# Layer 0 and attention scores in split fp32r halves, and two buffers of new values, in a two-layer attention kernel

## The chip, the cores and the metric

The kernel runs on one core of a Trainium2 chip. The metric is the device time of one execution in microseconds; for a kernel, the median of its runs. Five engines with queues of their own work side by side: TensorE multiplies (its weight loads are shown apart, as PEld), VectorE (DVE) and ScalarE (ACT) do elementwise work and take results out of PSUM, GpSimd (POOL) does elementwise work on SBUF and issues gathers, and SP issues transfers. They meet at semaphores: `wait_ge(sem, n)` holds a queue until the semaphore has reached n.

## The reference

The input x is 64 batches of 32 rows of 512 values. Layer 0 makes from x a conditioned copy y and adds to x a dense layer and a mixture of eight low-rank experts of y; layer 1 is attention over a paged cache and a feed-forward layer.

```python
# layer 0
y = (einsum(gelu(einsum(x masked, W_sess[session]) + b), W2) + b2) * tmask
q, k = y @ Wq.T, y @ Wk.T                     # eight experts, 32 values each
w = softmax((q * k).sum(-1) / sqrt(32))       # one weight per expert
x = x + y @ W.T + b + sum_e w[e] * (y @ A[e].T) @ Bm[e].T
# layer 1
q, k, v = x @ Wq.T, x @ Wk.T, x @ Wv.T        # 32 query heads, 8 key heads of 128
q, k = rope(rmsnorm(q)), rope(rmsnorm(k))
p = softmax(mask(q @ [cached k, k].T / sqrt(128)))   # 512 cached and 32 new keys
o = (p @ [cached v, v]) @ Wo.T
x = x + routed_sign_ffn(o)
```

## The kernel before

Six functions run one after the other, each in a block with one program per engine: `tables`, `sessions` and `layer0` for layer 0, then `projections`, `attention` and `output_ffn`. Up to the projections the 2048 rows are 16 tiles of 128; attention takes the 64 batches one by one.

An operand in split halves is a pair: the high half is the value rounded to fp32r by a ScalarE copy, the low half is what VectorE's subtraction leaves. `split3` (line 46) multiplies such pairs in three fp32r matmuls, high by high, high by low and low by high. An f32 matmul appears in the trace as two instructions, an fp32r one as one. Before the change the projections and the output product use `split3`; `sessions`, `layer0` and `attention` multiply in f32.

`sessions` computes y, transposed, into `yT`. Per tile TensorE does two products of 512 columns (line 307) and sixteen of 64 (line 320), ScalarE the gelu, VectorE the selected weights `wcur` (line 352), the bias (362) and the mask (366). GpSimd gathers the session weights and then computes cosines for all tiles (lines 246 to 295).

`layer0` copies a tile of `yT` to `yt` (ScalarE, line 542) and multiplies it by the routing weights (`psQK`, 512 columns in four chunks, line 515), by the expert inputs (`psA`, 128 columns, 518) and by the dense weights (`psR`, 512 columns, 524). VectorE and ScalarE make the expert weights, TensorE transposes them (526) and multiplies by `bm` (530) into the same `psR`; the result plus x plus bias is stored, transposed (509) and split into `xThi` and `xTlo` for the projections. GpSimd makes the rotary tables meanwhile.

`attention` runs an order written out by hand, in steps l of one key head each, eight to a batch, in groups of 32. In step l TensorE issues the scores of head l + 5 (line 1067, 544 columns as 288 and 256), the four transposes of the probabilities of head l + 2 (1085) and the products of head l (1100); every fourth step also transposes the new keys' share of four heads (`psN`, 1080) and adds the new values (`vnew`, 1107). VectorE takes the scaled and masked minimum of a score (1202), normalises (1211, 1215), copies outputs (1229) and makes masks (1187). ScalarE takes exponentials (1132) and copies transposed probabilities (1146, 1142). `psN` lies in unused columns of the second score buffer. SP loads a batch's key pages, new keys and queries into one of two buffers (968 to 980), waiting at line 970 until the scores that read the buffer are done, and the new values into a single buffer (989) once the batch ahead has used it. GpSimd gathers the value pages (1035).

Of the kernel before, what the change touches and what calls it, by code (L numbers as in the profile page):

```python
# [8 lines left out]
F32 = mybir.dt.float32  # L9
# [43 lines left out]
def tables(nc, t, d):  # L53

    with ExitStack() as ctx:
# [36 lines left out]
        def _(sp):  # L92
# [13 lines left out]
            for dst, src in ((t["b2"], d["b2"]), (t["freq"], d["freq"]), (t["qw"], d["qw"]), (t["kw"], d["kw"]),  # L106
                             (t["bias0"], d["b0"])):
                everywhere(dst, src).then_inc(t["small_in"], 16)
# [94 lines left out]
def sessions(nc, t, d):  # L203

    with ExitStack() as ctx:
# [16 lines left out]
        ypre = sb("ypre", [P, DC, BT, S])  # L222
# [14 lines left out]
        yT_ready = sem("s_yT_ready")  # L237
        angle_ready = sem("s_angle_ready")
# [3 lines left out]
        block = ctx.enter_context(nc.Block())  # L242

# [10 lines left out]
        @block.sync  # L254
        def _(sp):
            def load(tile, u):
                if not below(tile, 2):
                    sp.wait_ge(hid_mm, tile - 1)
                sp.dma_start(xt[u][:], d["x"][bass.ds(tile * P, P), :]).then_inc(x_in[u], 16)

            for u in range(2):
                load(u, u)
            sp.dma_start(t["w0"][:], d["w0"]).then_inc(t["weights_in"], 16)
            sp.dma_start(t["wqk"][:, :, 0, :], d["wq0"]).then_inc(t["weights_in"], 16)
            sp.dma_start(t["wqk"][:, :, 1, :], d["wk0"]).then_inc(t["weights_in"], 16)
            sp.dma_start(t["wa"][:], d["wa"]).then_inc(t["weights_in"], 16)
            sp.dma_start(t["bm"][:], d["bm"]).then_inc(t["weights_in"], 16)
# [64 lines left out]
        def _(act):  # L332
# [8 lines left out]

            act.wait_ge(bias_ready, 2)
            pairs(act, body)

        @block.vector
        def _(dve):
# [10 lines left out]
            def body(tile, u, turn):  # L357
# [4 lines left out]
                nc.vector.tensor_tensor(ypre[:], psY[u][:],  # L362
# [3 lines left out]
                nc.vector.tensor_tensor(t["yT"][:, :, bass.ds(tile * P, P)].rearrange("p c (b s) -> p c b s", s=S), ypre[:],  # L366
                                        t["tmask"][:, :, bass.ds(tile * BT, BT)].unsqueeze(3)
                                        .to_broadcast([P, DC, BT, S]), ALU.mult).then_inc(yT_ready, 1)
                dve.wait_ge(yT_ready, tile + 1)

# [27 lines left out]
            pairs(dve, body)  # L398


def layer0(nc, t, d):


    with ExitStack() as ctx:
# [9 lines left out]
        xt = [sb(f"xt{i}", [P, D]) for i in range(2)]  # L414
        x1 = [sb(f"x1_{i}", [P, D]) for i in range(2)]
        yt = [sb(f"yt{i}", [P, DC, P]) for i in range(2)]
# [9 lines left out]
        whT = sb("whT", [P, P])  # L426
# [9 lines left out]
        yt_ready = sem("l0_yt_ready")  # L436
# [10 lines left out]
        whT_ready = sem("l0_whT_ready")  # L447
# [12 lines left out]
        def _(sp):  # L460
# [11 lines left out]
            for u in range(2):  # L472
                load(u, u)
            for w in range(2):
# [7 lines left out]
        def _(pool):  # L482
# [10 lines left out]
            for w, ca, sa in ((t["qw"], t["cosq"], t["sinq"]), (t["kw"], t["cosk"], t["sink"])):  # L493
                w1 = w[:, 0:half].unsqueeze(1).to_broadcast([P, NT, half])
                w2 = w[:, half:HD].unsqueeze(1).to_broadcast([P, NT, half])
                then(nc.gpsimd.tensor_tensor(ca[:, :, 0:half], t["cos"][:], w1, ALU.mult))
                then(nc.gpsimd.tensor_tensor(ca[:, :, half:HD], t["cos"][:], w2, ALU.mult))
                then(nc.gpsimd.tensor_tensor(sa[:, :, half:HD], t["sin"][:], w1, ALU.mult))
                then(nc.gpsimd.tensor_tensor(t["part"][:], t["sin"][:], w2, ALU.mult))
                then(nc.gpsimd.tensor_scalar(sa[:, :, 0:half], t["part"][:], -1.0, None, ALU.mult))  # L500

        @block.tensor
        def _(pe):
# [8 lines left out]
            def body(tile, u, turn):  # L512
                pe.wait_ge(yt_ready, tile + 1)
                for c in range(DC):
                    pe.matmul(psQK[:].rearrange("p a n -> p (a n)"), yt[u][:, c, :],
                              t["wqk"][:, c, :, :].rearrange("p a n -> p (a n)"), start=(c == 0), stop=(c == DC - 1))
                for c in range(DC):
                    mm = pe.matmul(psA[:].rearrange("p e r -> p (e r)"), yt[u][:, c, :], t["wa"][:, c, :],
                                   start=(c == 0), stop=(c == DC - 1))
                mm.then_inc(qk_mm, 1)  # L520
                if not below(tile, 2):
                    pe.wait_ge(x1_ready, tile - 1)
                for c in range(DC):
                    pe.matmul(psR[u][:], yt[u][:, c, :], t["w0"][:, c, :], start=(c == 0), stop=False)
                pe.wait_ge(wh_ready, tile + 1)
                pe.transpose(psT[:], wh[:].rearrange("p e r -> p (e r)"), t["ident"][:]).then_inc(whT_mm, 1)
                if not below(tile, 1):
                    x1_transposes(tile - 1, 1 - u)
                pe.wait_ge(whT_ready, tile + 1)
                pe.matmul(psR[u][:], whT[:], t["bm"][:], start=False, stop=True).then_inc(sum_mm, 1)  # L530

            pe.wait_ge(t["weights_in"], 16 * 5)
            pairs(pe, body)
# [3 lines left out]
        def _(act):  # L537
            def tile_sources(tile, u):

                if not below(tile, 2):  # L540
                    act.wait_ge(sum_mm, tile - 1)
                nc.scalar.activation(yt[u][:], t["yT"][:, :, bass.ds(tile * P, P)], ACT.Copy).then_inc(yt_ready, 1)

# [3 lines left out]

            def body(tile, u, turn):
                act.wait_ge(qk_mm, tile + 1)
                nc.scalar.activation(kk[:], psQK[:, 1, :], ACT.Copy, scale=1.0 / math.sqrt(DK)).then_inc(kk_ready, 1)  # L550
                if not among_last(tile, 1):
                    tile_sources(tile + 1, 1 - u)
                act.wait_ge(negm_ready, tile + 1)
                nc.scalar.activation(ex[:], sc[:], ACT.Exp, bias=negm[:, 0:1], accum_out=tot[:, 0:1]).then_inc(ex_ready, 1)
                act.wait_ge(whT_mm, tile + 1)
                nc.scalar.activation(whT[:], psT[:], ACT.Copy).then_inc(whT_ready, 1)
                if not below(tile, 1):
                    high(tile - 1)

            tile_sources(0, 0)  # L560
# [3 lines left out]
            pairs(act, body)  # L564
            high(NT - 1)

        @block.vector
        def _(dve):
# [6 lines left out]
            def residual(tile, u, turn):  # L575
# [5 lines left out]
                nc.vector.tensor_tensor(x1[u][:], xt[u][:], t["bias0"][:], ALU.add).then_inc(xb_ready, 1)  # L581

            def body(tile, u, turn):
# [5 lines left out]
                nc.vector.tensor_reduce(negm[:], sc[:], AX.X, ALU.max, negate=True).then_inc(negm_ready, 1)  # L589
                dve.wait_ge(ex_ready, tile + 1)  # L590
# [6 lines left out]
                residual(tile, u, turn)  # L597
                if not below(tile, 1):
                    low(tile - 1)
                dve.wait_ge(xb_ready, tile + 1)  # L600
                dve.wait_ge(sum_mm, tile + 1)
                nc.vector.tensor_tensor(x1[u][:], psR[u][:], x1[u][:], ALU.add).then_inc(x1_ready, 1)

            pairs(dve, body)
            low(NT - 1)
# [273 lines left out]
def attention(nc, t, d):  # L879
# [11 lines left out]
    W = L + S  # L891
    BANK = 512
    CUT = NPB // 2 * PSIZE
    FIRST = BANK + CUT - W
    with ExitStack() as ctx:
# [12 lines left out]
        vnew = sb("vnew", [P, HK // G4, G4, HD])  # L908
# [12 lines left out]
        psN = psS[1][:, BANK + CUT:BANK + CUT + ROWS]  # L921
        psT = [ps(f"psTp{i}", [P, L]) for i in range(2)]
        psO = [ps(f"psO{i}", [P, G4, ROWS]) for i in range(2)]
# [4 lines left out]
        vnew_in = sem("a_vnew_in")  # L928
        zeroed = sem("a_zeroed")
        rows_ready = sem("a_rows_ready")  # L930
        mask_ready = sem("a_mask_ready")
        s_mm = sem("a_s_mm")
# [17 lines left out]

        def groups(eng, body):
# [7 lines left out]
        def _(sp):  # L959
            pages = [sp.alloc_register(f"page{k}") for k in range(NPP)]  # L960
            used = sp.alloc_register("used")
            sp.reg_mov(used, 0)

            def batch(g, j, early=False):
# [15 lines left out]
                sp.dma_start(qst[i][:], d["qT"][bass.ds(b, 1), :, :].rearrange("a p n -> (a p) n")).then_inc(q_in[i], 16)  # L980

            def new_values(g, j):

                b = g * BT + j
                if not zero(b):
                    sp.wait_ge(pv_mm, b * NH)
                src = d["vn"].rearrange("(b s) (q h n) -> h b s q n", s=S, q=HK // G4, h=G4)
                for h in range(G4):
                    sp.dma_start(vnew[h * S:(h + 1) * S, :, h, :],
                                 src[h, bass.ds(b, 1), :, :, :].rearrange("a s q n -> (a s) q n")).then_inc(vnew_in, 16)  # L990
# [3 lines left out]
            sp.wait_ge(zeroed, 1)  # L994
# [22 lines left out]
        def _(pool):  # L1017
            nc.gpsimd.memset(vnew[:], 0.0).then_inc(zeroed, 1)
# [3 lines left out]
            def values(g, j, early=False):  # L1022
# [7 lines left out]
                pool.wait_ge(zeroed, 1)  # L1030
# [22 lines left out]
        def _(pe):  # L1053
            def scores(g, l):
# [4 lines left out]
                if l % G4 == G4 - 1 and not zero(m, G4):  # L1059
                    pe.wait_ge(pTn_ready, g * QUADS + l // G4)  # L1060
                if h == 0:
                    turn = g * (BT // 2) + l // NH // 2 + 1
                    pe.wait_ge(q_in[i], 16 * turn)
                    pe.wait_ge(k_in[i], 16 * NPB * turn)
                for cols, some in ((slice(FIRST, BANK), slice(0, NPB - NPB // 2)),
                                   (slice(BANK, BANK + CUT), slice(NPB - NPB // 2, NPB))):
                    mm = pe.matmul(psS[l % 2][:, cols].rearrange("p (k n) -> p k n", n=PSIZE),  # L1067
                                   qst[i][:, h * ROWS:(h + 1) * ROWS], kst[i][:, some, h, :], start=True, stop=True)
                mm.then_inc(s_mm, 1)

            def transposes(g, l, last=False):

                m = g * STEPS + l
                pe.wait_ge(p_ready, m + 1)
                if l % G4 == G4 - 1:

                    pe.wait_ge(s_ready, m + 1 if last and l == STEPS - 1 else m + 3)
                    pe.wait_ge(pn_ready, g * QUADS + l // G4 + 1)
                    first = l % NH - G4 + 1
                    pe.transpose(psN, pn_sb[:, first:first + G4, :].rearrange("p h s -> p (h s)"),  # L1080
                                 t["ident"][:]).then_inc(pTn_mm, 1)
                if not zero(m, 2):
# [708 lines left out]
```

## Time and profile before

| | |
|---|---|
| median of three runs | 2637.14 us (2635.72 to 2640.85) |
| the profiled execution | 2629.62 us, span 2627.8 us |
| TensorE busy | 2529.9 us, 96% of the span |
| weight loads busy | 2141.9 us, 82% |
| VectorE, ScalarE, GpSimd busy | 1309.8, 1331.6, 756.3 us (50%, 51%, 29%) |
| granted TensorE clock, mean | 0.989 |
| moved by DMA | 484.73 MB, mean 184 GB/s |

Busy shares are means over stages with different limits. A matmul's recorded length holds the way through the array, which the next one overlaps; what one costs in a row of them is the distance from its start to the next start.

### The profile page before, as it was taken

What the parts mean: (1) busy time and instruction counts of PE and PEld (TensorE: products, weight loads), DVE (VectorE), ACT (ScalarE), POOL (GpSimd) and SP (SyncE); (2) the same over time, 40 slices, a digit from 0 to 9 for tenths busy, and PEclk for the clock granted to TensorE, in tenths of its full rate; (3) what the DMA queues carried; (4) which work ended last, traced back from release to release, by engine and by line L of the source; (5) the groups of instructions that cost most, each with busy time, mean ns of one, the idle gap of its engine ahead of it and who ended that gap; (6) DMA issues with size and microseconds to landing.
All of it is one profiled execution on the core that took longest, in us unless ns stands there. A gap on an engine that the chain in (4) does not pass through costs nothing. (4 is left out here: it accounts for less than half of the span.)

```text
span 2627.8 us, 52317 instructions
## 1 busy us (share of the span) xinstructions
PE 2529.9 (96%) x15058; PEld 2141.9 (82%) x15058; DVE 1309.8 (50%) x3681; ACT 1331.6 (51%) x3856; POOL 756.3 (29%) x726
## 2 busy tenths in 40 slices
PE   6999999999998899999999999999999998999998
PEld 4555877778887798999999999999999887888886
DVE  5434555555540355555555555655565556333332
ACT  2223666666651455555565555656566555333331
POOL 5501777767770111121112112211221110101011
PEclk9999999999999999999999999999999999999998
DMA  3211333333333588888888888888888885232330
GB/s 118 83 56 56 96 95 95 112 93 95 96 117 134 182 276 267 271 271 276 270 275 272 279 271 272 270 277 276 274 277 268 280 302 184 89 111 96 103 104 36
DMA packets 366700, 484.73 MB, mean 184 GB/s; under 512 B 35584, under 2 KB 274432, under 8 KB 363952
## 3 DMA queue, kind: packets, MB, share of 16 engines
q1 hardware_dynamic: 310832, 315.66, 38.4%
q0 software_dynamic: 37376, 134.76, 14.7%
q10 hardware_dynamic: 18432, 33.56, 3.4%
q8 instruction: 32, 0.52, 0.1%
q14 instruction: 28, 0.23, 0.0%
HBM read 391.57 MB, written 92.27 MB: 184 GB/s over the span
## 5 line engine op out<-in xcount | busy, mean ns | idle before, releaser
L1067 PE MATMUL psS<-kst,qst 128*128 128x288 f32 (+1 forms) x2048 | 556.9, 395 | 11.6 <-DMA qst<-qT_dram 8.9
L1100 PE MATMUL psO<-pT,vst 128*128 128x128 f32 x4096 | 540.7, 275 | 0.0
L1215 DVE TENSOR_SCALAR p_sb<-p_sb,rtot 128x512 f32<-128x512 f32 x512 | 264.4, 516 | 533.6 <-PE psS L1067 531.3
L1146 ACT ACTIVATE pT<-psTp 128x512 f32<-128x512 f32 x512 | 305.6, 597 | 398.8 <-PE psTp L1085 380.5
L1100 PEld LDWEIGHTS psO<-pT,vst 128*128 128x128 f32 x4096 | 497.5, 192 | 0.0
L1132 ACT ACTIVATE p_sb<-p_sb,negm 128x544 f32<-128x544 f32 x512 | 383.1, 748 | 101.6 <-DVE negm L1202 73.3
L1067 PEld LDWEIGHTS psS<-kst,qst 128*128 128x128 f32 x2048 | 352.1, 192 | 67.5 <-DMA qst<-qT_dram 8.0
L1202 DVE CUSTOM_DVE_ANT_0 p_sb<-psS,mask 128x544 f32<-128x544 f32 x512 | 365.8, 715 | 6.4 <-PE psS L1067 6.4
L48 PE MATMUL psP<-whi,xThi 128*128 128x512 f32 x768 | 316.4, 412 | 12.8 <-ACT stage L833 9.1
L1085 PE MATMUL psTp<-ident,p_sb 128*128 128x128 f32 x2048 | 307.1, 273 | 0.0
L50 PE MATMUL psP<-whi,xTlo 128*128 128x512 f32 x768 | 302.7, 394 | 0.0
L49 PE MATMUL psP<-wlo,xThi 128*128 128x512 f32 x768 | 301.7, 393 | 0.0
L1085 PEld LDWEIGHTS psTp<-ident,p_sb 128*128 128x128 f32 x2048 | 251.9, 141 | 47.9 <-issue 0.2
L1035 POOL DMA_INDIRECT vst<-v_dram,rows x252 | 249.1, 988 | 109.9 <-issue 61.1
L1027 POOL COPY rows<-vrows 128x4 int32 (+1 forms) x63 | 11.7, 186 | 902.9 <-PE psO L1107 902.9
L789 ACT ACTIVATE squares<-psP 128x128 f32<-128x128 f32 x640 | 167.9, 277 | 190.0 <-PE psP L50 190.0
L714 POOL TENSOR_TENSOR straight<-straight,crossed 128x512 f32<-128x512 f32 x160 | 209.2, 1308 | 138.6 <-DVE crossed L856 138.6
L48 PE MATMUL psW<-wohi,oThi 128*128 128x512 f32 x512 | 206.2, 403 | 8.9 <-DVE wolo L1592 8.9
L50 PE MATMUL psW<-wohi,oTlo 128*128 128x512 f32 x512 | 200.9, 392 | 0.0
L49 PE MATMUL psW<-wolo,oThi 128*128 128x512 f32 x512 | 200.7, 392 | 0.0
L1524 ACT ACTIVATE oThi<-raw 128x256 fp32r<-128x256 f32 x256 | 85.5, 405 | 187.5 <-PE psW L50 135.7
L48 PEld LDWEIGHTS psP<-whi,xThi 128*128 128x128 f32 x768 | 145.5, 189 | 39.0 <-ACT stage L833 9.5
(183 smaller groups left out, 3325.4 us busy)
## 6 DMA issues: line engine op xcount, KB each, us to landing
kst<-kT_dram SPq DMA_DIRECT2D x1024, 128.0 KB
qT_dram<-stage SPq DMA_DIRECT2D x128, 256.0 KB, 2.3
qst<-qT_dram SPq DMA_DIRECT2D x64, 512.0 KB
oT_dram<-oT ACTq DMA_DIRECT2D x128, 256.0 KB, 3.2
raw<-oT_dram SPq DMA_DIRECT2D x32, 1024.0 KB, 6.5
wraw<-wqkv_dram SPq DMA_DIRECT2D x12, 1024.0 KB, 5.1
kTn_dram<-stage SPq DMA_DIRECT2D x32, 256.0 KB, 2.3
vn_dram<-stage SPq DMA_DIRECT2D x32, 256.0 KB, 2.0
```

The source lines that it names most:

```text
L48: pe.matmul(out, lhs[0], rhs[0], start=start, stop=False)
L49: pe.matmul(out, lhs[0], rhs[1], start=False, stop=False)
L50: return pe.matmul(out, lhs[1], rhs[0], start=False, stop=stop)
L714: nc.gpsimd.tensor_tensor(straight[u % 2][:], straight[u % 2][:], crossed[u % 2][:], ALU.add)\
L1035: nc.gpsimd.indirect_dma_start(vst[i][:, c, :], None, d["v"], bass.IndirectOffsetOnAxis(rows[i][:, c:c + 1], 0)).then_inc(v_in[i], 16)
L1067: mm = pe.matmul(psS[l % 2][:, cols].rearrange("p (k n) -> p k n", n=PSIZE), qst[i][:, h * ROWS:(h + 1) * ROWS], kst[i][:, some, h, :], st ...
L1085: mm = pe.transpose(psT[l % 2][:, c * P:(c + 1) * P], p_sb[:, l % NH, c * P:(c + 1) * P], t["ident"][:])
L1100: mm = pe.matmul(out[:, l % G4, :], vst[i][:, c, h * HD:(h + 1) * HD], pT[l % 4][:, c * P:(c + 1) * P], start=(l % G4 == 0 and c == 0), st ...
L1132: nc.scalar.activation(p_sb[:, h, :], p_sb[:, h, :], ACT.Exp, bias=negm[:, h:h + 1], scale=-1.0, accum_out=tot[:, h:h + 1]).then_inc(e_rea ...
L1146: nc.scalar.activation(pT[l % 4][:], psT[l % 2][:], ACT.Copy).then_inc(pT_ready, 1)
L1202: nc.vector.tensor_tensor_reduce(out=p_sb[:, h, :], in0=psS[l % 2][:, FIRST:FIRST + W], in1=mask[i][:], scale=-SCALE, scalar=BIG, op0=ALU. ...
L1215: nc.vector.tensor_scalar(p_sb[:, h, 0:L], p_sb[:, h, 0:L], rtot[:, h:h + 1], None, ALU.mult)\
```

## The change

`bias0` is loaded in `layer0` instead of `tables`. In `sessions` VectorE writes the biased value straight into `yT` and masks it there; ScalarE and VectorE, now with their tile loops written out, also split the routing and dense weights and `bm` into halves, one of nine parts a tile, and the first two tiles of y. In `layer0` routing, dense and expert products use `split3`, the loop over tiles is written out on TensorE, and the transposition and expert product lag one tile, the transposition of the result two; `sin`, `cos` and the raw `bm` lie in parts of the tables, which GpSimd fills in another order. In `attention` the heads with l % 4 != 0 use `split3`; the key halves have three slots, the query halves two sets. `psN` moves into the first transpose buffer and is written after the head's own four transposes. Queries are loaded ahead of the key pages, and a key buffer is released by the low halves and the unsplit scores. `vnew` has two buffers.

```diff
 # sessions, ScalarE (VectorE's loop subtracts in the same way, one tile later)
-            pairs(act, body)
+            for tile in range(NT):
+                body(tile, tile % 2, tile // 2)
+                if tile == 3:
+                    act.wait_ge(t["weights_in"], 16 * 5)
+                if 3 <= tile < 3 + PARTS:
+                    raw, hi, _ = weight_part(tile - 3)
+                    nc.scalar.activation(hi, raw, ACT.Copy).then_inc(whigh, 1)
+                if 2 <= tile < 4:
+                    high(tile - 2)
...
 # layer0, TensorE
+            def routes(tile):
+                if tile >= 2:
+                    pe.wait_ge(ylo_ready, tile - 1)
+                if tile >= 1:
+                    pe.wait_ge(prod_ready, tile)
                 for c in range(DC):
-                    pe.matmul(psQK[:].rearrange("p a n -> p (a n)"), yt[u][:, c, :],
-                              t["wqk"][:, c, :, :].rearrange("p a n -> p (a n)"), start=(c == 0), stop=(c == DC - 1))
+                    split3(pe, psQK[:].rearrange("p a n -> p (a n)"), y_parts(tile, c), weight_parts(1, c),
+                           c == 0, c == DC - 1)
...
+            for tile in range(NT):
+                routes(tile)
+                if tile >= 1:
+                    route_transpose(tile - 1)
+                if tile >= 2:
+                    x1_transposes(tile - 2, tile % 2)
+                dense(tile)
+                if tile >= 1:
+                    experts(tile - 1)
...
 # attention, SP
                 if not early:
                     sp.reg_add(used, used, NH)
-                    sp.wait_ge(zeroed, 1)
-                    sp.wait_ge(s_mm, used)
+                    sp.wait_ge(zeroed, 2)
+                    sp.wait_ge(s_mm, direct)
+                    sp.wait_ge(low_ready, used)
+                    sp.reg_add(direct, direct, NH)
+                sp.dma_start(qst[i][:], d["qT"][bass.ds(b, 1), :, :].rearrange("a p n -> (a p) n")).then_inc(q_in[i], 16)
...
-                if not zero(b):
-                    sp.wait_ge(pv_mm, b * NH)
+                if not zero(b, 2):
+                    sp.wait_ge(pv_mm, b * NH - NH)
...
 # attention, TensorE, scores (the wait for pTn_ready is gone)
+                if split(l):
+                    pe.wait_ge(low_ready, m + 1)
...
+                    if split(l):
+                        q, row = h // G4, slice((h % G4 - 1) * ROWS, h % G4 * ROWS)
+                        part = slice(some.start * PSIZE, some.stop * PSIZE)
+                        mm = split3(pe, psS[l % 2][:, cols], (qhi[i][:, q, row], qlo[i][:, q, row]),
+                                    (khi[:, slot(l), part], klo[:, slot(l), part]), True, True)
+                    else:
...
 # attention, ScalarE: high(g, l + AHEAD + TURNED) ends each step
+            def high(g, l):
+
+                m, i, h = g * STEPS + l, l // NH % 2, l % NH
+                turn = g * (BT // 2) + l // NH // 2 + 1
+                if split(l):
+                    if h == 1:
+                        act.wait_ge(k_in[i], 16 * NPB * turn)
+                    if not zero(m, NH // 2 + 1):
+                        act.wait_ge(s_mm, g * STEPS + slot_used(l) + 1)
+                    nc.scalar.activation(khi[:, slot(l), :].rearrange("p (k n) -> p k n", n=PSIZE), kst[i][:, :, h, :],
+                                         ACT.Copy).then_inc(high_ready, 1)
+                else:
...
+                    nc.scalar.activation(qhi[i][:, h // G4, :], qst[i][:, (h + 1) * ROWS:(h + G4) * ROWS], ACT.Copy)\
+                        .then_inc(high_ready, 1)
...
 # attention, VectorE: a step is now norm, scores_done, low, least
+                    if ahead and not ends:
+                        scores_done(g, l + AHEAD)
+                        low(g, l + AHEAD + 1)
                     if ahead:
                         least(g, l + AHEAD)
```

## Rows read from the trace of the kernel before

**Rows 1.** Windows by stage: us, engines' busy us, clock, DMA share, GB/s.
```profile
84.00:240.00 156.00, 153.35 (x494) 78.15 (x495) 62.37 (x143) 38.56 (x99) 25.01 (x10) 0.98 0.20 66
...
883.00:2183.00 1300.00, 1287.36 (x9344) 1178.11 (x9344) 757.25 (x2366) 771.43 (x1664) 258.85 (x313) 1.00 0.84 271
```

**Rows 2.** Waits, whole span: total us, times, longest us.
```profile
PE psO L1107 <- DMA vnew<-vn_dram: 8.3, 10, 1.7
```

**Rows 3.** Timeline of TensorE in attention: start us, us, engine, line, operation.
```profile
1502.61 0.27 PE L1080 MATMUL psS<-ident,pn_sb 128*128 128x128 f32 x1
...
1504.05 1.08 PE L1067 MATMUL psS<-kst,qst 128*128 128x288 f32 x4
...
1504.97 0.60 PE L1085 MATMUL psTp<-ident,p_sb 128*128 128x128 f32 x4
...
1506.30 1.08 PE L1067 MATMUL psS<-kst,qst 128*128 128x288 f32 x4
...
1512.61 0.27 PE L1080 MATMUL psS<-ident,pn_sb 128*128 128x128 f32 x1
```

**Rows 4.** Timeline of TensorE in the projections.
```profile
501.24 0.40 PE L50 MATMUL psP<-whi,xTlo 128*128 128x512 f32 x1
...
501.47 0.40 PE L48 MATMUL psP<-whi,xThi 128*128 128x512 f32 x1
```

**Rows 5.** Timeline of TensorE in layer 0.
```profile
201.18 3.60 PE L515 MATMUL psQK<-wqk,yt 128*128 128x512 f32 x8
...
204.61 1.05 PE L518 MATMUL psA<-wa,yt 128*128 128x128 f32 x8
...
205.50 3.60 PE L524 MATMUL psR<-w,yt 128*128 128x512 f32 x8
...
210.54 1.02 PE L515 MATMUL psQK<-wqk,yt 128*128 128x512 f32 x2
```

**Rows 6.** Groups by form: shapes, count, busy us, mean ns, idle before.
```profile
L542 ACT ACTIVATE yt<-yT 128x512 f32 x12 | 7.5, 621 | 0.0
...
L1600 DVE TENSOR_TENSOR oTlo<-raw,oThi 128x256 fp32r<-128x256 f32 x256 | 91.1, 418 | 124.6 <-ACT oThi L1524 124.6
...
L1592 DVE TENSOR_TENSOR wolo<-wo_first,wohi 128x2048 fp32r<-128x2048 f32 x4 | 9.0, 2285 | 0.4 <-ACT wohi L1513 0.4
```

**Rows 7.** Timeline of VectorE in attention.
```profile
1505.17 0.70 DVE L1215 TENSOR_SCALAR p_sb<-p_sb,rtot 128x512 f32<-128x512 f32 x1 [1.08 <-PE psS L1067]
...
1507.82 0.72 DVE L1202 CUSTOM_DVE_ANT_0 p_sb<-psS,mask 128x544 f32<-128x544 f32 x1
...
1508.46 0.16 DVE L1211 RECIPROCAL rtot<-tot 128x1 f32<-128x1 f32 x1
...
1510.56 0.49 DVE L1215 TENSOR_SCALAR p_sb<-p_sb,rtot 128x512 f32<-128x512 f32 x1 [1.94 <-PE psS L1067]
...
1511.81 0.68 DVE L1229 COPY oT<-psO 128x512 f32<-128x512 f32 x1
```

**Rows 8.** Waits of SP's queue, whole span.
```profile
SPq L970 <- PE psS L1067: 127.6, 60, 2.9
```

**Rows 9.** Timeline of all engines in sessions.
```profile
34.74 0.94 POOL L278 DMA_INDIRECT wsel<-w_sess_dram,wrows  x1 [0.30 <-DMA wsel<-w_sess_dram,wrows]
...
35.27 0.43 DVE L352 TENSOR_TENSOR wcur<-wsel,seen 128x256 f32 x1 [0.60 <-PE psH L307]
...
38.33 1.90 PE L320 MATMUL psY<-w,hid 128*128 128x64 f32 x16
...
41.83 1.89 PE L320 MATMUL psY<-w,hid 128*128 128x64 f32 x16
...
59.55 2.35 POOL L295 TENSOR_TENSOR cos<-cosk,cos 128x1024 f32<-128x1024 f32 x1
...
59.74 2.45 DVE L352 TENSOR_TENSOR wcur<-wsel,seen 128x256 f32 x1 [0.25 <-DVE yT L366]
```

**Rows 10.** One line's instructions: shortest/median/longest ns, first and last start.
```profile
L842 DVE TENSOR_TENSOR wlo<-wraw,whi x48: 677/684/1795, 243.4 to 785.4; 128x512 fp32r<-128x512 f32 x48
```

More of the change, by code:

```diff
@@ L520, in body, with route_transpose, dense @@
                 mm.then_inc(qk_mm, 1)
-                if not below(tile, 2):
+            def route_transpose(tile):
+                pe.wait_ge(wh_ready, tile + 1)
+                if tile >= 1:
+                    pe.wait_ge(whT_low, tile)
+                pe.transpose(psT[:], wh[:].rearrange("p e r -> p (e r)"), t["ident"][:]).then_inc(whT_mm, 1)
+            def dense(tile):
+                if tile >= 2:
                     pe.wait_ge(x1_ready, tile - 1)
                 for c in range(DC):
-                    pe.matmul(psR[u][:], yt[u][:, c, :], t["w0"][:, c, :], start=(c == 0), stop=False)
@@ L525, in body @@
[L525 to L530, printed above, removed]
-            pe.wait_ge(t["weights_in"], 16 * 5)
-            pairs(pe, body)
+                    split3(pe, psR[tile % 2][:], y_parts(tile, c), weight_parts(0, c), c == 0, False)
@@ L534, in _ @@
+            route_transpose(NT - 1)
+            x1_transposes(NT - 2, 0)
+            experts(NT - 1)
             x1_transposes(NT - 1, 1)
@@ L537, in _ @@
         def _(act):
[L538 to L542, printed above, removed]
             def high(tile):
@@ L546, in high, with routed @@
                 nc.scalar.activation(t["xThi"][:, :, bass.ds(tile * P, P)], psX[:], ACT.Copy).then_inc(hi_ready, 1)
+            def routed(tile):
+                act.wait_ge(whT_mm, tile + 1)
+                if not below(tile, 1):
+                    act.wait_ge(sum_mm, tile)
+                nc.scalar.activation(whT_hi[:], psT[:], ACT.Copy).then_inc(whT_high, 1)
             def body(tile, u, turn):
@@ L597, in body @@
                 residual(tile, u, turn)
+                if not below(tile, 2):
+                    low(tile - 2)
                 if not below(tile, 1):
[L599 to L602, printed above, removed]
+                    result(tile - 1, 1 - u)
             pairs(dve, body)
+            routed(NT - 1)
+            low(NT - 2)
+            result(NT - 1, 1)
             low(NT - 1)
@@ L949, in zero, with split, slot, slot_used @@
             return isinstance(x, int) and x < n
+        def split(l):
+            return l % G4 != 0
+        def slot(l):
+            return (l % NH - l % NH // G4 - 1) % SLOTS
+        def slot_used(l):
+            gone = [n for n in range(l - 1, l - NH, -1) if split(n)]
+            return gone[SLOTS - 1]
         def groups(eng, body):
@@ L1120, in group @@
                     if l + TURNED < STEPS or not last:
-                        transposes(g, l + TURNED, last)
+                        transposes(g, l + TURNED)
                     products(g, l)
@@ L1164, in group @@
                         send(g, l // G4 - 1)
+                    if l + AHEAD + TURNED < STEPS or not last:
+                        high(g, l + AHEAD + TURNED)
             def send(g, q):
```

243 lines of the change are left out of this document (166 added, 77 removed).

## The prediction

> **What bounds the kernel now.** I read the windows by stage first. In attention the matmul engine is busy in 1287 of 1300 us at a granted clock of 1.00 (the 2.4 GHz level), while VectorE has 757 and ScalarE 771; layer 0 (84 to 240 us) looks the same, 153 of 156 at 0.98 [rows 1]. The waits name only one thing that TensorE itself stands for in that stage more than once or twice: new values, 8.3 us in ten waits [rows 2]. The matmul rows of attention then give the price of each step. Scores are issued at 1504.05 and the transposes at 1504.97, so one head's scores (544 columns as two halves, each in two f32 passes) take 0.92 us; transposes and products take the 1.33 us up to 1506.30; the extra transpose of the new keys' share is what 1502.61 to 1504.05 has over 1.33, 0.11; and four heads, from one transpose of the new keys' share to the next, take 1512.61 - 1502.61 = 10.00 us [rows 3]. With 512 heads that is 1280 us, almost the whole stage, so a nanosecond off the matmuls counts unless another engine's order gets in the way.
>
> **What a split pass costs.** The projections already multiply in split halves: three fp32r passes for 512 columns, issued 0.23 us apart [rows 4]. An f32 matmul of 512 columns in layer 0 is two passes; eight passes take 204.61 - 201.18 = 3.43 us, 0.429 each [rows 5]. So f32 costs 0.858 and the split form 0.69. Half an f32 pass would be 0.2145; the fp32r pass costs 0.0155 more.
>
> **Scores of three heads in four.** They lose 0.92 us and gain six passes (288 and 256 columns, three each). No row shows fp32r at these widths. Lower bound: exactly half of f32, 3 x 0.46 / 2 = 0.69 us. With the excess of 0.0155 on every pass it is 0.69 + 0.09 = 0.78; with the excess as 7% it is 0.74. Upper bound: moving columns and weights share one read, so 512 + 128 columns take 0.23, 0.36 ns each; then (288 + 128 + 256 + 128) x 0.36 x 3 = 0.86. I take 0.76, between the two nearest readings. That saves 0.16 us in 3 x 128 = 384 heads: **-61 us** (-88 to -22). The Trainium skill, "TensorE: Matmul & The Clock Gate", section "Back-to-back issue gap", gives N / 2.4 + 2.5 ns for a pass at the full clock: 216 ns at 512 columns, where this trace has 230. It differs, so the row decides; by the page the six passes would take 0.69 us, the sum would gain 86 us, not 61, and the time would be some 2529.
>
> **The halves have to be made.** ScalarE copies each split head's keys (544 columns) to fp32r and VectorE subtracts; for the unsplit head's turn they do it for the queries of three heads (384 columns). A ScalarE copy of 512 columns in SBUF takes 621 ns; in proportion 660 and 466 ns. VectorE's subtraction takes 418 ns for 256 columns and 2285 for 2048, 1.04 ns a column and 151 at the start: 718 and 551 ns [rows 6]. Per four heads ScalarE goes from 771 / 1300 x 10.0 = 5.9 us to 8.4, VectorE from 5.8 to 8.5 [rows 1]. Both stay below the new 9.52 (10.00 - 3 x 0.16), which is what hides them; uncovered they would cost 2.5 and 2.7 us per four heads. The narrow place is VectorE's order. The low half of a head stands between the wait for one score and the reduction of it, so between the end of head 5's scores and the start of head 7's it does low(6), the minimum, the output copy, reciprocal and scaling, low(7). An instruction starts 0.08 before the recorded end of the one ahead of it (the minimum takes 0.72, the next starts 0.64 later), so, with reciprocal and scaling at 0.20 and 0.40: 0.20 from score to VectorE (1504.97 to 1505.17) + 0.64 + 0.64 + 0.60 + 0.60 + 0.72 + 0.05 = 3.45 us [rows 3, 7]. TensorE's own work between the same points is two transposes and products (1.33 each), a transpose of 0.11 and scores of 0.76: 3.53. It fits by 0.08. Where a gather runs, scaling is seen at 0.70 instead of 0.49 [rows 7], and gathers run in one group of four in two: 64 x 0.13 = 8 us at most, 0 at least; I take **+5** with the transfers below.
>
> **Loosened waits, buffers, queues.** Two new-value buffers end the 8.3 us of waits [rows 2]: **-8** (0 if the transfer is late anyway). The key tile is now freed by VectorE's last low half instead of the last scores, about 1.3 us earlier in the round, and wanted by ScalarE's copy instead of the scores, about 0.6 us earlier; queries go first on SP's queue, ahead of the 17 key transfers. A batch lasts 20.0 us and SP waits 127.6 / 60 = 2.1 us of it for its release [rows 8], so its issuing needs some 18; at 19.0 us a batch it still waits about 1. DMA share goes from 0.84 to 0.88 [rows 1]. ScalarE now holds exponentials behind its wait for keys; cover is what SP has left. The start has one subtraction more before each of the first heads: **+2** (0 to 4). The transpose of the new keys' share moves behind the head's four, same price.
>
> **Layer 0.** Per tile 18 f32 passes of 512 columns (QK, dense, experts) become 27 fp32r passes: 18 x 0.429 - 27 x 0.23 = 1.51 us of a tile of 9.36 [rows 4, 5]. Sixteen tiles: -24; the first tile is issued before the clock has risen, where both forms lose. The rest of a tile, 9.36 - 7.72 = 1.64, holds eight passes of the 128-column product (0.89) and five transposes (0.55), so some 0.2 of waiting for the transposed expert weights; the expert product now lags one tile and that wait goes (-3), but one more copy and subtraction end the stage (+1); GpSimd's tables slow VectorE's two-input work in the first tiles (+1). VectorE's work per tile, 62.4 / 16 = 3.9 us [rows 1] and 1.0 new, stays well under the new 7.7. **-25** (-28 to -19).
>
> **Sessions.** Unrolled, with nine weight parts and two low halves given to VectorE, one a tile. A tile lasts 41.83 - 38.33 = 3.50 us, set by TensorE [rows 9]. Between two output matmuls VectorE has the bias (512 columns out of PSUM, 0.68 as attention's output copy [rows 7]), the mask (as many columns) and the next weights (0.43), and gains a subtraction of 512 columns, 0.68: some 2.7 us with handoffs, covered. But for ten operations (24 us at 2.35 each, seven tiles) GpSimd computes cosines, and then a two-input operation can stand for the whole of one: 2.45 us beside a GpSimd operation of 2.35, where alone it is 0.43 [rows 9]. One such block more in a tile makes VectorE's 2.7 us 4.7, against 3.5; in all seven tiles that is 8 us. Half of them blocked: **+4** (0 to +8). The Trainium skill, "SBUF — State Buffer", section "SBUF: two separate sides", says that a VectorE operation with two SBUF inputs is locked out for the whole of a GpSimd operation that reads SBUF; the trace agrees (2.45 us), and by that rule, with every part blocked, it would be +8. The bias load leaves the first stage; the first matmul there waits for session weights, so nothing.
>
> **Sum.** -61 + 5 - 8 + 2 - 25 + 4 = -83 us. The profiled execution took 2629.6 (span 2627.8), the median is 2637.1; from the median: **2554 us**.
>
> **The rivals.**
> *Half passes.* fp32r costs half of f32 at these widths: 0.23 a head, -88 in place of -61, but the VectorE order above then lacks the cover and gives back some 5: about 2532. For: f32 passes show no excess; against: 0.23 at 512 columns [rows 4]. The Trainium skill's page on TensorE, named above, gives the same 0.69 a head; that rule has this rival's chance.
> *VectorE's order becomes the bound.* Were a low half 0.90 instead of 0.72 (strided reads of the key tile are in no row), the chain is 3.81 against 3.53, 0.28 per four heads or +36: about 2590.
> *One read for both streams.* 0.86 a head: -22 in place of -61, about 2593. For: 128 columns of weights are loaded in every pass; against: nothing but its distance.
> *The other side: GpSimd's lock in attention.* Beside GpSimd's elementwise work in the projections the same subtraction of 512 columns goes up to 1795 ns from a median of 684 [rows 10]. If its gathers did that to each low half, VectorE's 8.5 us per four heads would pass 10.0 at 1.2 us a half; slower than before, with 25 + 8 - 6 = 27 us won elsewhere, from 10.25, that is 1.3 us. At 1.5 us it is 10.85, +109 - 27: about 2719. Against: beside a gather a two-input operation took its 0.43 [rows 9], and GpSimd is busy in only 259 of 1300 us [rows 1].
> *The split doesn't pay:* if waits eat the whole gain in attention, layer 0 alone leaves some 2615.
>
> **How the numbers follow.** Chances: forecast 0.45 (2540 to 2572), half passes 0.15, VectorE's order 0.20, one read 0.11, nothing in attention 0.03, the lock 0.06. From 2520 (half passes and no stall) to 2596 leaves out less than 2 in 10. About 0.2% is what a measurement of this kernel can tell. Faster 0.92, same 0.02, slower 0.06.
>
> **What would show it.** Score passes 0.12 to 0.14 us apart; four heads in 9.5 to 9.6 us; no wait for new values; TensorE's waits for low halves under 0.1 us each; a layer 0 tile of 7.7 us; sessions longer by a few us. Wrong if TensorE waits for VectorE or ScalarE in every group of four, if low halves measure far above 0.72, or if TensorE's clock falls in attention.

## The result and the profile after

The changed kernel takes 2602.39 us (median of 4 runs, 2599.35 to 2606.86), the kernel before beside it 2636.52; the ratio is 0.9862, 95% interval 0.985 to 0.9874. That is 1.3 to 1.4% faster, clear of the spread: 34 us where 83 were predicted, and 6 us above the upper end of the range. Between the two profiled executions (spans of 2627.8 and 2601.5 us) it is 26.3 us. The windows by stage, as in [rows 1]:

```profile
89.00:222.00 133.00, 124.94 (x640) 104.70 (x640) 80.52 (x175) 36.06 (x101) 26.13 (x11) 0.98 0.25 82
862.00:2155.00 1293.00, 1248.34 (x10109) 1209.16 (x10109) 1076.66 (x2878) 997.55 (x2176) 270.51 (x313) 0.99 0.83 273
```

Layer 0 is 23 us shorter than the 156 of before in these windows. Attention lasts 1293 us in place of 1300, and TensorE is busy in only 1248 of them: it has room that it did not have. The waits of TensorE in attention (total us, times, longest us; before in [rows 2]) say for what it stands:

```profile
PE psO L1237 <- DMA vnew<-vn_dram: 34.1, 27, 2.6
PE psS L1196 <- DMA kst<-kTn_dram: 15.3, 4, 7.7
PE psS L48 <- DVE klo L1350: 2.7, 3, 0.9
```

The wait for new values that the second buffer was to end has grown from 8.3 us to 34.1. The split itself is in order: 2.7 us for low halves. Of the 15.3 us for keys 7.7 are one wait at the start of the stage, where the kernel before has one of 7.6 for queries. TensorE's timeline shows a group of four heads, and the next one with such a wait (before in [rows 3]):

```profile
1487.17 0.40 PE L48 MATMUL psS<-khi,qhi 128*128 128x288 f32 x1
1487.41 0.29 PE L49 MATMUL psS<-klo,qhi 128*128 128x288 f32 x1
1487.54 0.29 PE L50 MATMUL psS<-khi,qlo 128*128 128x288 f32 x1
1487.67 0.28 PE L48 MATMUL psS<-khi,qhi 128*128 128x256 f32 x1
...
1488.03 0.60 PE L1209 MATMUL psTp<-ident,p_sb 128*128 128x128 f32 x4
...
1496.78 0.40 PE L48 MATMUL psS<-khi,qhi 128*128 128x288 f32 x1
...
1500.31 1.06 PE L1230 MATMUL psO<-pT,vst 128*128 128x128 f32 x8
1503.99 1.13 PE L1237 MATMUL psO<-pTn,vnew 128*128 128x128 f32 x8 [2.62 <-DMA vnew<-vn_dram]
```

From 1487.17 to 1496.78 four heads take 9.61 us, against 10.00 before. Over the whole stage the median of the 128 groups is 9.62 us, but 31 groups are over 0.3 us longer than it; the groups' mean is 10.03 (before: median 10.00, mean 10.11, 11 such groups). In sum the groups stand 51.8 us above their median now and stood 13.5 above it before.

What SyncE's queue does meanwhile, and GpSimd's, in the same stretch:

```profile
1473.55 2.85 SPq L1111 DMA_DIRECT2D vnew<-vn_dram  x4
1477.74 0.36 SPq L1093 DMA_DIRECT2D qst<-qT_dram  x1
1485.34 8.33 SPq L1099 DMA_DIRECT2D kst<-kT_dram  x16
1493.85 0.33 SPq L1101 DMA_DIRECT2D kst<-kTn_dram  x1
1494.49 2.93 SPq L1111 DMA_DIRECT2D vnew<-vn_dram  x4
1497.89 0.48 SPq L1093 DMA_DIRECT2D qst<-qT_dram  x1
```

```profile
1474.56 1.31 POOL L1158 DMA_INDIRECT vst<-v_dram,rows  x1 [0.77 <-POOL rows L1150]
1476.17 0.94 POOL L1158 DMA_INDIRECT vst<-v_dram,rows  x1 [0.31 <-issue]
1477.41 0.94 POOL L1158 DMA_INDIRECT vst<-v_dram,rows  x1 [0.30 <-issue]
1478.66 0.94 POOL L1158 DMA_INDIRECT vst<-v_dram,rows  x1 [0.31 <-issue]
```

The new values issued from 1494.49 are those that TensorE stands for until 1503.99. They come last: behind the queries, a hole of 7.2 us, and 17 key transfers. The hole is two register loads, which no count of busy time holds (the address of the page table, then its 16 page numbers); one line's instructions, shortest/median/longest ns, in the kernel before and in the changed one:

```profile
L973 SPq TENSOR_LOAD <-table_dram_ptr x63: 836/2150/3819, 880.2 to 2133.4; - x63
L973 SPq TENSOR_LOAD <-table_dram x63: 1667/2099/4584, 882.0 to 2135.4; - x63
```

```profile
L1096 SPq TENSOR_LOAD <-table_dram_ptr x63: 1033/3213/4770, 859.8 to 2101.6; - x63
L1096 SPq TENSOR_LOAD <-table_dram x63: 1693/2962/5665, 861.0 to 2106.2; - x63
```

In the mean they took 2.3 + 2.3 = 4.6 us a batch and now take 3.2 + 3.0 = 6.2 (means over the stage, both sides). SyncE's waits for the key tile's release, 2.1 us a batch in [rows 8], are 32.0 us in 28 waits now: in most batches it goes straight from one to the next.

### The profile page after: what moved, and what is told of

Same layout as the page of the kernel before. It is cut to its first block and busy times, and to the rows that moved or that the text cites. A ratio compares the mean times of both kernels' runs of the same rounds, so it can differ in the third digit from the quotient of the medians.

```text
span 2601.5 us, 55001 instructions
## 1 busy us (share of the span) xinstructions
PE 2467.3 (95%) x15970; PEld 2203.0 (85%) x15970; DVE 1655.4 (64%) x4234; ACT 1558.7 (60%) x4377; POOL 770.8 (30%) x727
## 5 line engine op out<-in xcount | busy, mean ns | idle before, releaser
L1350 DVE TENSOR_TENSOR klo<-kst,khi 128x544 fp32r<-128x544 f32 x384 | 277.5, 723 | 190.4 <-PE psS L50 146.0
L1158 POOL DMA_INDIRECT vst<-v_dram,rows x252 | 260.4, 1033 | 109.6 <-issue 60.8
L1378 DVE TENSOR_SCALAR p_sb<-p_sb,rtot 128x512 f32<-128x512 f32 x512 | 249.7, 488 | 18.3
L48 PE MATMUL psS<-khi,qhi 128*128 128x288 f32 (+1 forms) x768 | 256.4, 334 | 2.7 <-DVE klo L1350 2.7
L1267 ACT ACTIVATE khi<-kst 128x544 fp32r<-128x544 f32 x384 | 249.1, 649 | 8.7 <-DMA kst<-kTn_dram 8.1
L1209 PEld LDWEIGHTS psTp<-ident,p_sb 128*128 128x128 f32 x2048 | 242.6, 141 | 13.0 <-issue 0.3
L50 PE MATMUL psS<-khi,qlo 128*128 128x288 f32 (+1 forms) x768 | 222.6, 290 | 0.0
L49 PE MATMUL psS<-klo,qhi 128*128 128x288 f32 (+1 forms) x768 | 220.8, 288 | 0.0
```

The costliest lines, as they stand in the source:

```text
L48: pe.matmul(out, lhs[0], rhs[0], start=start, stop=False)
L49: pe.matmul(out, lhs[0], rhs[1], start=False, stop=False)
L50: return pe.matmul(out, lhs[1], rhs[0], start=False, stop=stop)
L1158: nc.gpsimd.indirect_dma_start(vst[i][:, c, :], None, d["v"], bass.IndirectOffsetOnAxis(rows[i][:, c:c + 1], 0)).then_inc(v_in[i], 16)
L1209: mm = pe.transpose(psT[l % 2][:, c * P:(c + 1) * P], p_sb[:, l % NH, c * P:(c + 1) * P], t["ident"][:])
L1267: nc.scalar.activation(khi[:, slot(l), :].rearrange("p (k n) -> p k n", n=PSIZE), kst[i][:, :, h, :], ACT.Copy).then_inc(high_ready, 1)
```

## The experiments

The theory at the outset: SyncE's queue, made longer by its register loads, has become the bound of attention. Rivals: the transfers themselves (the DMA engines are 0.83 busy), and the mere order in which new values are issued. Two measures are kept apart: SyncE's total, what it needs for one batch, and the way, the time from the key tile's release to the new values that come last behind it. Each time is the median of 4 runs (10 for the pages of two batches), the ratio is to the kernel before on the same chip. Calls in the edits are cut short with dots.

**Pages read once**, in the changed kernel and in the one before.

```
+                    if early:
                         sp.load(pages, d["table"]...)
```

> The changed kernel with the page numbers read into SyncE's registers once; every batch then fetches the pages of batch 1, so the attention's result is another. The bytes and the number of transfers stay. SyncE's queue as the bound: a batch of the changed kernel takes SyncE 20.0 us, of which the two register loads are 6.3; without them it needs some 13.7 and TensorE's own 4 heads in 9.6 us hold: 128 x (10.03 - 9.61) = 53 us less than the changed kernel, some 2549. The transfers themselves as the bound (the 16 DMA engines are 0.87 busy in attention): the same bytes, so 2600 as before the edit. VectorE's or TensorE's own order as the bound: also 2600.

> The kernel before, with the page numbers read once (every batch then fetches the pages of batch 1; the attention's result is another). SyncE's queue as the bound of the changed kernel alone: here SyncE waits 2.1 us of each 20.0, so its loads are covered by TensorE; at most the 8.3 us of waits for new values go, 2629 to 2637. If SyncE were a bound already before the change: 20 us or more less, under 2617.

The changed kernel came to 2551.98 us (0.9663, 0.9635 to 0.9691), no group of four over 9.71 us; the kernel before to 2621.7 (0.9923, 0.9893 to 0.9953). The bytes are the same, which speaks against the transfers; but every batch fetches the same pages here, and it takes the run with only the loads moved, further down, which fetches the right ones in 2549.84 us, to settle it. The 50 us that are missing stand behind the register loads. The kernel before had lost some 19 to them too, between the two forecasts for it; in its trace the sum of the groups above their median falls from 13.5 us to 1.6. With the loads out of both, the change is worth 2621.7 - 2552.0 = 70 us.

**Order on the queue.** Queries last (as before), new values first, or the loads ahead of the queries (the second, in words):

```
-  new_values(g, j - 1) behind batch(g, j)
+  new_values(g, j - 1) ahead of batch(g, j)
```

> The changed kernel with the queries' transfer put back behind the keys on SyncE's queue. SyncE's queue as the bound, with the register loads made longer by the 512 KB transfer ahead of them: the loads fall from 6.3 to 4.7 us, SyncE needs 18.4 us of a batch, TensorE's 19.2 set the time: about 45 us less than the changed kernel, some 2557; if the loads stay at 6.3, nothing, 2602. The transfers as the bound: the same bytes, 2602.

> The changed kernel with the new values of a batch issued ahead of the next batch's queries and keys, not behind them. If only their place in the order makes them late: TensorE's 34 us of waits for new values go and the time is 2560 to 2570. SyncE's queue as the bound: the same instructions in another order take the same 20.0 us a batch; the wait moves from the new values to the keys, and the time stays within 6 us of 2602.

> The changed kernel with the register loads still behind the release but ahead of the queries' transfer. If the queries' 512 KB, issued just before, are what makes the loads long (3.2 and 3.0 us, where the kernel before has 2.4 and 2.3): they come back to 2 to 2.4 each, the way from the release to the new values falls from 19.5 to about 18 us, and with waits of 1.3 us in the mean most of them go: 2560 to 2580. If the loads stay at 3 each, whatever is ahead of them: 2595 to 2605.

Queries last: 2610.12 us (0.987, 0.9823 to 0.9916), nothing gained; the loads stayed at 5.8 us a batch, and TensorE waited 33.6 us for new values although SyncE itself waited 53.5 us for releases: not SyncE's total but the way from the release to the new values held this run. New values first: 2568.33 (0.9728, 0.9699 to 0.9757), the forecast of the order, against the theory as it stood. Loads ahead of the queries: 2578.39 (0.9764, 0.9742 to 0.9786), but the loads still take 5.7 us: the queries are not what makes them long. TensorE's waits for new values are 17.6 us there; why half of them went with the loads hardly shorter is not shown.

**Off SyncE, or fewer loads.** New values issued by GpSimd behind its gathers; or, with new values first, 32 page numbers read for two batches at once.

> The changed kernel with the new values issued by GpSimd, right behind the four gathers of the same batch, in place of SyncE. Theory one, the order: new values come a batch earlier and on another queue than the keys, so TensorE's 34 us of waits for them go; and SyncE loses 3.0 of the 19.4 us that a batch takes it, so it falls below TensorE's 19.2 and the rest of the gap to the run with pages read once goes too: 2552 to 2560. Theory two, SyncE's queue has nothing to do with what is left in the run with values first, and the transfers are the limit: 2568, as there. If GpSimd's own issues hold up its gathers: above 2570.

> New values first, and the page numbers of two batches read at once into 32 registers: two register loads for two batches, not four. If a load's time is mostly a fixed part (the load of the table's address, one number, takes 3.0 us where 16 page numbers take 3.1), SyncE needs 16.4 us of a batch in place of 19.4 and waits again; the rest of the way to the run with pages read once goes: 2552 to 2557. If it goes with the count of numbers, SyncE saves 1.5 us: 2556 to 2562. If keys come late in the run with values first for another reason than SyncE's queue: 2568.

GpSimd: 2561.24 us (0.9704, 0.9679 to 0.9729), 1 us above the forecast by the order, no wait for new values, and TensorE still stands 9.3 us for keys while SyncE waits 162 us for releases. Pages of two: 2641.94 (1.0, 0.9979 to 1.002), a clear miss. SyncE's and TensorE's waits in it:

```profile
SPq L1114 <- PE psO L1240: 165.3, 30, 10.3
```

```profile
PE psS L1199 <- DMA kst<-kTn_dram: 63.7, 30, 5.9
```

The doubled load takes 3.2 + 4.7 us (medians) at one place, so every second batch has its keys 2 us later, TensorE stands for them, and the SyncE time saved in the batch between is spent waiting. Part of the loss follows from these waits: behind its start the granted clock is at 0.5 (the 1.2 GHz level) for 41 us of the stage, where the run with only the loads moved, further down, has none; by estimate, half of 41, that is some 20 us. A smaller total is worth nothing if the way from release to keys grows.

**The loads ahead of the wait**, taken from their place behind the queries, with new values first, and alone:

```
+                if not zero(b):
+                    sp.load(pages, d["table"]...)
                 if not early:
                     ...
                     sp.wait_ge(low_ready, used)
```

> New values first, and the register loads of a batch put ahead of the new values and of the wait for the key tile's release, not behind it. The same instructions: if SyncE's total of 19.4 us a batch is the bound of the run with values first, the time stays at 2568 within 4 us. If it was the way from the release to the keys (6 us of loads in it) that made keys late, that way is 6 us shorter and the time is 2552 to 2557.

> The changed kernel with only the register loads put ahead of the wait for the release; the new values stay behind the keys. If the length of the way from the release over loads, queries and keys to the new values is what makes them late (19.5 us with 6 to 6.5 of loads in it), it is now 13 us and TensorE's waits of 34 us go: 2550 to 2558, as with values first and loads ahead together. If new values are late because they lie behind 17 key transfers, whenever these are issued: 2585 to 2602. The loads, which now come behind the new values and 12 us behind the queries' transfer, should take under 2 us each, as in the run with both.

2550.33 us (0.9656, 0.9635 to 0.9677) and 2549.84 (0.9672, 0.9655 to 0.9688): both beat both kernels, with no group over 9.7 us. The second is the changed kernel with the load alone moved; its register loads, and its SyncE and GpSimd timelines:

```profile
L1088 SPq TENSOR_LOAD <-table_dram_ptr x63: 832/875/1812, 860.0 to 2049.2; - x63
L1088 SPq TENSOR_LOAD <-table_dram x63: 1666/1680/6967, 861.9 to 2051.0; - x63
```

```profile
1476.23 0.35 SPq L1095 DMA_DIRECT2D qst<-qT_dram  x1
1476.78 9.33 SPq L1100 DMA_DIRECT2D kst<-kT_dram  x16
1486.30 0.35 SPq L1102 DMA_DIRECT2D kst<-kTn_dram  x1
1486.85 2.87 SPq L1112 DMA_DIRECT2D vnew<-vn_dram  x4
```

```profile
1473.05 1.31 POOL L1159 DMA_INDIRECT vst<-v_dram,rows  x1 [0.78 <-POOL rows L1151]
...
1492.29 1.31 POOL L1159 DMA_INDIRECT vst<-v_dram,rows  x1 [0.78 <-POOL rows L1151]
```

The hole behind the queries is gone, and new values start 10.6 us behind them, not 16.8. The loads, now in the 3 us behind 1489.7, lie just ahead of the next gathers and take 2.8 us a batch in the mean, not 6.2. So this edit shortens the way and the total at once, and doesn't tell the two apart.

**Way or total, and what makes a load long.** The loads ahead, written twice; ahead, with one number more read first; and GpSimd's gathers three heads later with SyncE untouched (`pool.wait_ge(pv_mm, b * NH - NH + 3)`).

> As the run with only the register loads ahead of the wait, with the same numbers loaded a second time there. That run had SyncE waiting 155 us in 60 batches, 2.6 each, and its loads took 2.7 a batch; loaded twice, SyncE needs about 19.2 us of a batch, near the 19.4 of the changed kernel, but the way from the release to the new values stays at 13 us. If the way decides: 2550 to 2562 (no slack is left in SyncE's total). If SyncE's total decides: about 2590 to 2602, as in the changed kernel.

> As the run with only the register loads ahead of the wait, with one page number loaded a first time there as well (two short register loads more). The doubled run left SyncE no wait at all, so its total had become the bound there; this one should add some 2 to 3 us to the 16.6 that SyncE needs of 19.2, so that it waits a little, 0.3 to 0.8 us a batch, as in the changed kernel (0.6) and in the run with the loads ahead of the queries (0.7), but with the short way from the release. If the way decides as long as SyncE still waits: 2550 to 2556. If what is left of SyncE's total decides alone: like those two runs, 2575 to 2600.

> The changed kernel with one constant changed on GpSimd: the four gathers of a batch wait for three heads more of products, some 7 us; SyncE's program is untouched. In the traces the two register loads take 0.9 and 1.7 us where the last gather was issued more than 5 us before, and 3 us each where they fall beside the gathers, as they do in the changed kernel (gathers and key tiles are released within some 4 us of each other). If the gathers are what makes the loads long: loads back to 0.9 and 1.7, SyncE's way and total both 3.6 us shorter, all of the loss gone: 2550 to 2556. If the queries' transfer right ahead of them makes them long, or their place as such: 2595 to 2605. If the gathers themselves now come too late for the products of their batch: above 2605, with TensorE waiting for cached values.

Written twice: 2594.13 us (0.9805, 0.9742 to 0.9868), its four runs from 2568.46 to 2604.63. One number more: 2556.47, 2564.12, 2602.47 and 2614.89 us, no one time. Neither program does on the chip what was expected of it. Where four loads a batch were meant, line 1089 of the first shows three, two of the table's address and one of its 16 numbers:

```profile
L1089 SPq TENSOR_LOAD <-table_dram_ptr x125: 836/2012/4547, 858.2 to 2103.5; - x125
L1089 SPq TENSOR_LOAD <-table_dram x63: 1712/1858/5568, 860.1 to 2104.7; - x63
```

The second shows the same three; its line 1089, the number more, loads only the address. So these are eight runs with the same loads, one more than in the run with the loads ahead, and they spread over 58 us. In the trace of the first (the run of 2601.59 us) the loads run into the gathers in nearly every batch, SyncE never waits for a release, and TensorE stands 38.4 us for new values: there SyncE's total is the bound. The trace of the second (2564.12 us) changes within the stage. The loads of the address in its lines 1089 and 1090, first to 1112 us and then from there:

```profile
L1089 SPq TENSOR_LOAD <-table_dram_ptr x12: 867/2582/3588, 876.3 to 1099.6; - x12
L1090 SPq TENSOR_LOAD <-table_dram_ptr x12: 839/1783/3078, 877.3 to 1103.4; - x12
```

```profile
L1089 SPq TENSOR_LOAD <-table_dram_ptr x46: 857/893/1545, 1119.1 to 1983.2; - x46
L1090 SPq TENSOR_LOAD <-table_dram_ptr x46: 837/849/1020, 1120.2 to 1984.8; - x46
```

Up to 1112 us the loads fall among the gathers; from there most lie over 10 us behind the last one, and TensorE stands for no new values until 2091. So the same loads run late and long or on time and short. That being late puts them beside the gathers, and long loads keep it late, is a reading of these two traces; what ended it in the second is not shown. Gathers later: 2598.71 us (0.9832, 0.9813 to 0.9852). The loads and TensorE's waits:

```profile
L1096 SPq TENSOR_LOAD <-table_dram_ptr x63: 1322/1860/2379, 862.0 to 2106.5; - x63
L1096 SPq TENSOR_LOAD <-table_dram x63: 1742/1759/4897, 864.5 to 2108.0; - x63
```

```profile
PE psO L1230 <- DMA vst<-v_dram,rows: 42.0, 48, 2.4
```

With SyncE's program untouched the loads fell from 3.2 + 3.0 to 1.9 + 1.8 and the wait for new values went; so the gathers make the loads long, by what means is not shown (the first is still 1 us longer than alone; the queries are issued right ahead of it). The time did not follow, because the gathers themselves came too late for their products: 42 us.

**Parts of the change alone.**

> The changed sessions and layer 0 with the attention of the kernel before. The two profiles put layer 0 at 26 us less and the sessions at 4 us more: 2615 to 2618 in place of 2638, if the parts add up. If the attention of the changed kernel gained its 10 us as a whole from starting in another state, this would come out at 2602 as well.

> The changed kernel with one new-value buffer in place of two, filled, as in the kernel before, once the products of the batch ahead are over. By the prediction the second buffer is worth the 8.3 us of waits of before: about 2610. By the way from the key tile's release: SyncE comes to the new values 16 us after the release in any case, and by then the products of the batch ahead have been over for about 1 us, so the second buffer gives at most a few tenths of a us a batch in the order that the changed kernel has: 2600 to 2608. If the buffer itself were what makes new values late, far more: above 2620.

Sessions and layer 0 with the attention of before: 2617.95 us (0.9907, 0.9884 to 0.993), as the two traces add up. One new-value buffer: 2605.83 (0.9869, 0.9845 to 0.9892), the same as two.

## Why the prediction was wrong

Term by term, in the two traces:

- **Scores**, -61 predicted. 128 x (10.00 - 9.62) = -49. Behind the first pass of a head, one of 288 columns takes some 0.13 us and one of 256 some 0.12; six at that pace are 0.75, as taken. But the first pass behind f32 work takes 0.22 in the median (0.24 in the rows above, 1487.17 to 1487.41), so a head's six take 0.84; the products ahead come out 0.08 shorter in two split heads of three. A split head saves 0.13 us and not 0.16: a mis-sized term, 12 us. The rivals on the pass width did not come about: the passes lie between half of f32 (0.12 and 0.11) and one read (0.15 and 0.14).
- **VectorE's order**, +5 with the transfers. It never bound: a low half takes 723 ns in the mean (718 were taken) and VectorE still waited 146 us ahead of it for TensorE's scores:

```profile
L1350 DVE TENSOR_TENSOR klo<-kst,khi 128x544 fp32r<-128x544 f32 x384 | 277.5, 723 | 190.4 <-PE psS L50 146.0 <-PE psS L1196 37.2 <-ACT qhi L1274 1.5
```

- **New values and SyncE's queue**: this is the step that failed. "Two new-value buffers end the 8.3 us of waits" at -8, and "its issuing needs some 18; at 19.0 us a batch it still waits about 1". The groups stand 51.8 us above their median in sum, against 13.5 before: +38 in place of -3. The buffer was not what made new values late (one does as well). They are late because SyncE issues them last in a string that begins with the release, and that string holds two register loads which the prediction took for a fixed part of the 18 us, without a row for them. They took 4.6 us and take 6.2: with the key tile's earlier release the first of them starts 3.7 us behind the first gather of the batch, where it started 4.5 behind it (medians), so nearer to them, and the run with the gathers later shows what that distance does; and TensorE's batch shrank from 20.0 us to 19.2. Some 5 of the 38 us, by estimate, are the clock, a sign of being wrong that the prediction had named: behind waits of 2.6, 3.2 and 4.0 us it was granted at 0.5 (1.2 GHz) for 10 us in all, where the kernel before, past the start of the stage, had 1.00.
- **Attention's start**, +2. From the first score to the first product it is 10.3 us before and 14.5 after: +4.
- **Layer 0**, -25. First product to the first projection went from 159.6 to 133.4 us: -26. A tile takes 7.6 us; 7.7 were predicted.
- **Sessions**, +4. The first product of layer 0 starts 4.4 us later: 1.5 before the first session matmul, and 2.5 in one tile, in which a subtraction took 2.72 us beside a GpSimd operation of 2.60, as the prediction had it for that pair of engines. It makes the selected weights late, which is 1.1 of the 2.5; the other 1.4 lie in the four products behind that wait, 3.22 us to the next start in place of 1.82, at a granted clock of 0.52 (66 to 68 us), for which the prediction had no term:

```profile
61.73 2.72 DVE L431 TENSOR_TENSOR w_lo<-wraw,w_hi 128x512 fp32r<-128x512 f32 x1
```

```profile
61.30 2.60 POOL L303 TENSOR_TENSOR sink<-cosk,sink 128x1024 f32<-128x1024 f32 x1
```

```profile
65.68 3.43 PE L315 MATMUL psH<-s_xt,wcur 128*128 128x512 f32 x4 [1.54 <-DVE wcur L373]
```

```profile
66.00:68.00 2.00, 2.00 (x3) 0.67 (x2) 1.93 (x4) 0.00 (x0) 1.92 (x2) 0.52 0.00 0
```

Attention by these terms: -49 + 38 + 4 = -7, and its first score to its last product went from 1299.5 to 1293.6. With the loads moved, the time is 2549.84, 87 us under the kernel before: near the forecast of -83, by -49 for scores and -13.5 for stalls that the kernel before had as well, not by -61 and -8; that it comes near is no support for those terms.

The rival "waits eat the whole gain in attention" (2615) was the nearest in mechanism, and had a chance of 0.03: it named no wait, and SyncE's spare time of 2.1 us a batch was read as cover. The trace of the changed kernel says which of the two it was in the main: 22 of TensorE's 27 waits for new values, 29.1 of the 34.1 us, are for values of a round that SyncE had begun by waiting, over 0.1 us, for its release. It was not behind then, and the values came late all the same: that is the way. With queries last all 25 waits are of this kind, with the loads written twice none of 29. What stays open is how much of the 50 us SyncE's total adds; in the changed kernel both come from the same loads.

## What to carry to other kernels

An engine's queue that issues transfers is costed instruction by instruction, with the register loads that no busy time counts; its idle time before a wait is no cover for what is queued behind that wait. What doesn't depend on a release belongs ahead of the wait for it. Where a stage gets shorter, look for the transfer issued last in each round, and count from its release to its use.

## What was not expected of the hardware

A register load of the page table's address takes 0.88 us in the median and one of 16 page numbers 1.68 where the last gather lies over 10 us back (the loads ahead of the wait); beside the four gathers they take 3.2 and 3.0, and up to 4.8 and 5.7 (the changed kernel). The first fp32r pass behind f32 matmuls takes 0.22 us in the median at 288 columns where the next takes 0.13. And the same loads of one program can be long for a stretch of a stage and short from there on, with nothing in the traces to tell the two apart but where they fall against another engine's gathers.
